# First attention: one in four copies of turned probabilities out of PSUM on ScalarE instead of VectorE

### Which function is being tuned?

```python
q1, q2 = (q[..., :DH], q[..., DH:])
k1, k2 = (k[..., :DH], k[..., DH:])
s1 = jnp.einsum('bhqd,bhkd->bhqk', q1, k1) * SCALE + attn_mask
s2 = jnp.einsum('bhqd,bhkd->bhqk', q2, k2) * SCALE + attn_mask
attn = softmax(s1) - lam * softmax(s2)
out = jnp.einsum('bhqk,bhkd->bhqd', attn, v)
out = out / sqrt(mean(out * out) + EPS) * rms_scale * (1.0 - LAMBDA_INIT)
x = x + tanh(g_xattn[0]) * (out.reshape(...) @ W_o)
```

### Which lines change?

Of every four units, the copy of the fourth (unit number 3 modulo 4) is made by ScalarE, after its four exponentials of the unit three later and before its part of that unit's `task`. VectorE makes the other three. ScalarE's copies count on a semaphore of their own, `lastT_ready`; TensorE waits for it before it turns into the bank that such a copy empties, and before it multiplies by the values. The data and the arithmetic are unchanged.

```diff
+        probsT_ready, lastT_ready = sem("probsT_ready"), sem("lastT_ready")
...
             def turn(u):
                 pe.wait_ge(scaled, u + 1)
-                wait(pe, probsT_ready, u - 1)
+                if u % 4 == 1:
+                    wait(pe, lastT_ready, (u - 1) // 4)
+                else:
+                    wait(pe, probsT_ready, (u - 2) // 4 * 3 + (u - 2) % 4 + 1)
...
             def weigh(g):
-                pe.wait_ge(probsT_ready, 4 * g + 4)
+                pe.wait_ge(probsT_ready, 3 * g + 3)
+                pe.wait_ge(lastT_ready, g + 1)
...
                     last.then_inc(exp_ready, 1)
+                if 0 <= u - COPY < UNITS and (u - COPY) % 4 == 3:
+                    v = u - COPY
+                    act.wait_ge(turned, v + 1)
+                    wait(act, head_summed, v // 4 - 1)
+                    nc.scalar.activation(PT[:, v % 8].rearrange("p a b -> p (a b)"), psT[v % 2][:], ACT.Copy)\
+                        .then_inc(lastT_ready, 1)
                 for name, k in tasks(u):
                     task(name, k, psM)
...
-                if 0 <= u - COPY < UNITS:
+                if 0 <= u - COPY < UNITS and (u - COPY) % 4 != 3:
                     v = u - COPY
                     dve.wait_ge(turned, v + 1)
                     wait(dve, head_summed, v // 4 - 1)
```

More of the change, by code:

```diff
@@ L89, in differential @@
         rec_ready, coef_ready, scaled = sem("rec_ready"), sem("coef_ready"), sem("scaled")
-        turned, probsT_ready, head_summed = sem("turned"), sem("probsT_ready"), sem("head_summed")
+        turned, head_summed = sem("turned"), sem("head_summed")
+        probsT_ready, lastT_ready = sem("probsT_ready"), sem("lastT_ready")
         oT_ready, group_turned, group_done = sem("oT_ready"), sem("group_turned"), sem("group_done")
```

### Where does the old version spend its time?

The page is one execution under the profiler, slowest core; times in us unless marked ns, Lnnn a source line. Parts: engine busy times, 40 slices in busy tenths (PEclk is TensorE's granted clock), DMA queues, the critical chain, the costliest instruction groups (busy, mean ns, idle before and its releaser), DMA issues.

```text
span 1041.0 us, 21434 instructions
## 1 busy us (share of the span) xinstructions
PE 923.5 (89%) x6695; PEld 727.0 (70%) x6695; DVE 742.5 (71%) x2630; ACT 651.5 (63%) x1879; POOL 478.7 (46%) x716
## 2 busy tenths in 40 slices
PE   3689899899998836899989999979999999999998
PEld 3567777777776624688866666766777767669987
DVE  4599999999999826476532322377877778776785
ACT  2588899899988803422213433336677777787874
POOL 2267787877876645026800020337052111027994
PEclk9799999999999957999999999997999999999999
DMA  8988998998898109502213242437644354204550
GB/s 187 228 193 184 188 200 178 191 196 185 179 180 190 43 11 341 209 1 82 102 52 111 88 130 68 102 76 158 148 77 64 57 136 65 38 7 167 183 183 31
DMA packets 106110, 135.53 MB, mean 130 GB/s; under 512 B 10192, under 2 KB 79760, under 8 KB 105872
## 3 DMA queue, kind: packets, MB, share of 16 engines
q1 hardware_dynamic: 96768, 119.88, 49.4%
q0 software_dynamic: 3072, 8.39, 2.7%
q10 hardware_dynamic: 6160, 5.90, 1.6%
HBM read 79.87 MB, written 16.52 MB: 93 GB/s over the span
## 4 chain that ended last, share of the span: by engine, by line
PE 44%; POOL 5%; DVE 4%; issue 2%; ACT 1%; DMA 1%; DVEq 0%; POOLq 0%; ACTq 0%
PE r_up L1525 7%; PE r_up L836 7%; PE r_up L769 5%; PE r_up L1515 5%; PE r_spare L1468 4%; PE r_down L781 4%; PE r_down L852 3%; PE r_down L1538 3%; POOL p_own L1421 2%; POOL p_wide L1421 2%; PE r_up L1468 1%; DVE x L1005 1%; PE r_spare L828 1%; PE r_up L844 1%; PE r_spare L1475 1%
## 5 line engine op out<-in xcount | busy, mean ns | idle before, releaser
L412 ACT ACTIVATE d_Z<-d_Z,d_negmax 128x256 f32<-128x256 f32 x512 | 253.4, 498 | 46.7 <-DVE d_negmax L498 45.5
L498 DVE CUSTOM_DVE_ANT_0 d_Z<-d_scores,d_bias 128x256 f32<-128x256 f32 x512 | 191.1, 410 | 13.8 <-DMA d_bias<-in_mask_full 7.3
L240 POOL TENSOR_SCALAR d_second<-d_Z,d_coef,minus_lambda 128x256 f32<-128x256 f32 x256 | 142.7, 567 | 34.5 <-PE d_turned L327 23.4
L325 PE MATMUL d_turned<-ident,d_Z 128*128 128x128 f32 x512 | 129.6, 292 | 1.6 <-POOL d_second L240 1.6
L1720 ACT ACTIVATE p_Z<-p_Z,p_small 128x256 f32<-128x256 f32 x256 | 114.9, 500 | 18.6 <-DVE p_small L1883 17.7
L327 PE MATMUL d_turned<-ident,d_second 128*128 128x128 f32 x512 | 122.6, 278 | 0.0
L1883 DVE CUSTOM_DVE_ANT_0 p_Z<-r_up,p_bias 128x256 f32<-128x256 f32 x256 | 97.1, 418 | 11.7 <-PE r_up L1515 11.7
L315 PE MATMUL d_scores<-d_k_st,d_q_st 48*128 48x256 f32 x512 | 65.4, 335 | 42.4 <-DVE d_negmax L498 34.2
L412 ACT ACTIVATION_READ_ACCUMULATOR d_Z<-d_Z,d_negmax 128x1 f32 x512 | 96.8, 189 | 0.0
L769 PE MATMUL r_up<-r_xT,r_Wup 128*128 128x512 f32 x384 | 91.9, 395 | 5.3 <-POOL r_Wdown L685 5.3
L1525 PE MATMUL r_up<-ident,p_Z 128*128 128x128 f32 x512 | 85.3, 290 | 9.4 <-issue 7.7
(11 more groups left out here) (249 smaller groups left out, 2089.2 us busy)
## 6 DMA issues: line engine op xcount, KB each, us to landing
d_bias<-in_mask_full SPq DMA_DIRECT2D x64, 512.0 KB, 7.1
d_k_st<-d_k_src SPq DMA_DIRECT2D x96, 128.0 KB, 5.6
d_q_st<-d_q_src SPq DMA_DIRECT2D x96, 128.0 KB, 6.7
p_own_raw<-in_L_ffn_w SPq DMA_DIRECT2D x10, 1024.0 KB, 7.3
p_wide<-p_k_src SPq DMA_DIRECT2D x48, 128.0 KB, 4.2
p_wide<-p_q_src SPq DMA_DIRECT2D x48, 128.0 KB, 4.3
p_PT<-in_L_ffn_w SPq DMA_DIRECT2D x6, 1024.0 KB, 6.2
r_slots<-r_zeros SPq DMA_DIRECT2D x1, 4992.0 KB, 15.9
```

What stands on the lines that cost most here:

```text
L240: last = nc.gpsimd.tensor_scalar(second[:, v % 2, q, :], Z[:, v % 4, 1, q, :], coef[:, v % 4, q:q + 1], mem["minus_lambda"][:, v % H:v % H ...
L325: nc.tensor.matmul(out, Z[:, u % 4, 0, q, k * P:(k + 1) * P], ident[:], is_transpose=True, start=True, stop=False)
L412: last = nc.scalar.activation(Z[:, u % 4, m, q, :], Z[:, u % 4, m, q, :], ACT.Exp, bias=negmax[:, u % 4, m, q:q + 1], scale=-1.0, accum_ou ...
L498: nc.vector.tensor_tensor_reduce(Z[:, u % 4, m, q, :], psS[u % 2][m][:, q * S:(q + 1) * S], bias[:, u % MASKS, q, :], -1.0, FLT_MAX, ALU.a ...
```

### How long did it take before?

| | before |
|---|---|
| time, median of 3 runs (lowest to highest) | 1046.78 us (1044.95 to 1047.44) |
| profiled execution: its own time | 1042.71 us |
| profiled execution: span | 1041.0 us |
| busy: TensorE / VectorE / ScalarE / GpSimd | 923.5 / 742.5 / 651.5 / 478.7 us |
| mean granted clock of TensorE | 0.959 of full speed |

### Did it help?

New time over old: 1.0037, so close to no change.

| | before | with the change |
|---|---|---|
| time, median of 18 runs (lowest to highest) | 1045.81 us (1040.08 to 1048.63) | 1049.23 us (1046.46 to 1051.87) |
| ratio, with its 95% interval | | 1.0037 (1.0024 to 1.0051) |
| profiled execution: its own time, span | 1042.71 us, 1041.0 us | 1049.56 us, 1047.8 us |
| first instruction of ScalarE behind the first attention | 390.32 us | 392.18 us |

The kernel is slower by 3.4 us. The two profiled executions differ by 6.8 us, but only 1.86 us of that had come about when the first attention was over; the rest came in stages whose code is the same (over all the traces of this study that remainder lies between 650.7 and 655.6 us). The medians decide the size, the traces the mechanism.

A forecast was written before the change was run, and what follows sets the result against it. VectorE was taken as the bound of the first attention, with ScalarE next; of 22 us taken off VectorE, ScalarE leaves some 14, about half is lost, and 6 to 7 us reach the end: 1040 us, range 1033 to 1047.

The forecast's parts named there:

- VectorE is the bound, so 0.68 us in four units come free: First attention, steady stretch: VectorE busy 49.91 and 49.94 of 50 us; 32 copies of 0.68 us leave it, 22 us.
- ScalarE leaves 0.45 us per four units: First attention: ScalarE's roughly 9.2 busy us in four units become about 9.8, the next bound; some 14 us gained over 32.
- About half of the 14 us is lost to loose buffering: First attention: reciprocals waiting for exponentials, bunched ScalarE evictions and the unsaturated opening 50 to 100 us leave 6 to 7 us.
- The other side: First attention: ScalarE's bunched evictions hold VectorE's reciprocal 0.2 us more per four units than VectorE gains; about 1053 us, slower 0.10.

### Why was the prediction wrong?

The prediction was 1040 us (1033 to 1047), faster with a chance of 0.75; measured were 1049.23 against 1045.81 us, slower by 0.37% (0.24 to 0.51%).

- **Main cause.** The copy was taken out of short units of VectorE and put into units in which ScalarE has a projection to evict anyway. VectorE makes the reciprocals of one unit between the second and third of its four row passes (mask and row minimum) of the next, so it can be only half a unit ahead of ScalarE's exponentials. In the unit of the fourth copy VectorE had 2.04 or 2.37 us of work; without the copy it has 1.44 or 1.77, arrives early, and waits. ScalarE took 2.46 us there from its first exponential to the first of the next unit, with a projection's eviction in between; with the copy it takes 2.93. With the third copy moved instead, taken from units of 3.17, 2.84, 4.16 and 2.89 us and put where ScalarE has only exponentials, the kernel took 1033.29 us, 14.0 us less than the 1047.32 us of the kernel before beside it.

- **"VectorE is the bound, so 0.68 us in four units come free": right on the bound, wrong on what follows.** VectorE was busy for 99.8% of the stretch, as read. In 16 units of the steady part its four copies do fall away, 2.41 us by the distances between starts (0.60 us each; a copy's 0.68 us overlap the instruction behind it). But in front of its reciprocals the distance grows by 2.76 us, and in front of the second halves of three evictions, whose first half ScalarE now makes later, by 0.60 us. That is 0.95 us lost in 16 units; 40.74 became 41.73 us. With the copy left out altogether, so that ScalarE's work stayed as it was, the kernel took 1043.36 us: it won only 4.0 us of the 19 us that VectorE was spared.

- **"ScalarE leaves 0.45 us per four units": this is the step that failed.** It set ScalarE's idle time of four units against the copy of one, as if the idle time were one pool. (The room was even larger than the sum had it: from start to start the copy took 0.48 us of ScalarE, not 0.59.) In the kernel before, 3.47 of the 3.68 us for which ScalarE waits for VectorE's row minima in 16 units lie right behind the exponentials of the units in which the third copy is made, one unit ahead of the place that the copy was given. So that idle time is still there in the change (17.6 us in 200, before 18.4). With one more activation put in that place alone, and nothing taken from VectorE, the kernel took 1056.55 us, 9.2 us more. With the third copy the same load went into the idle places, and ScalarE's waits for row minima in that stretch fell from 18.4 to 0.8 us. The Trainium skill, on its page Perfetto Trace Analysis, section Identifying the Most-Contended Engine, says to find the engine of highest occupancy and to optimize it first. Here that was VectorE, and whether relieving it paid was decided by the units from which the work was taken and into which it was put.

- **"About half of the 14 us is lost to loose buffering": named, but mis-sized.** The text gave the very cause, the reciprocal that waits for the unit before and the two evictions in one unit of ScalarE, and then a loss of half the gain without working it out along the units. The whole gain went, and 3.4 us more.

- **The other side was right in kind.** It had ScalarE's bunched evictions hold the reciprocal by 0.2 us per four units more than VectorE gains, at a chance of 0.10 and 1053 us. The steady part shows 0.25 us per four units (0.99 in 16). In the traces the end came lower because the last 16 units and the drain win 3.5 us. ScalarE has no projections of a coming batch to evict there, which fits the cause above, but TensorE's clock differs there too (0.78 before, 0.86 after), so that gain shows nothing by itself.

- **The parts and the whole.** With the copy left out the kernel is 4.0 us faster, with one more activation on ScalarE 9.2 us slower, together 5.2 us slower; the change is 3.4 us slower (2.5 to 5.3). The intervals of the two parts are wide (0.7 to 4.8 us faster, 5.8 to 12.5 us slower): the sum agrees, and shows no more than that.

What stays open: how much of the loss inside the stage is TensorE's clock. The trace of the change has one drop in the steady part (granted clock 0.66 from 190 to 195 us), in a batch of 42.50 us beside 41.66 us for one at full clock; the kernel before has none between 118 and 322 us. One trace of each doesn't tell how often that happens. The times of single runs do go with the clock: the kernel before took 1047.74 to 1048.78 us in six runs with a mean of 0.954 over the whole kernel, and 1041.22 to 1045.04 us in five runs with 0.961 to 0.964. But the mean over all runs is 0.958 for both kernels, and the change lies an estimated 3.3 us above a straight line of time by clock through the 17 runs of the kernel before that were made beside the experiments, so the mean clock doesn't explain that it is slower. Of the four copies only the third and the fourth were tried on ScalarE; the first and the second were not.

### What carries over to other kernels?

In a pipeline of in-order engines that exchange work in every unit, an engine's idle share is no pool: before moving work, write down for each position of the repeating pattern how long each engine takes there, take from a long unit of the full engine, and put where the receiver waits. Look for the instruction that ties the two together (here a reciprocal in the middle of the next unit): it says by how much an early engine can run ahead, and so how much of a saving it keeps. When a move is lost in such a pattern, shift it by one position before giving it up; here that one step was worth 16 us.

### What did the runs show of the hardware?

ScalarE's copy of 128x512 float32 out of PSUM took 575 ns, VectorE's 682 ns, so for this shape ScalarE was the quicker of the two; the same activation from SBUF to SBUF took 617 ns. The Trainium skill, on its page VectorE: DVE Perf Modes, in the section on the TRN2 errata, gives ScalarE at 1.2 GHz a fixed 172 cycles out of PSUM and 224 out of SBUF, plus the elements of a row over a mode factor. With a factor of 1, 512 elements come to an estimate of 570 and 613 ns. For these two copies the traces agree.

TensorE's granted clock fell from the level of 2.4 GHz towards that of 1.2 GHz in the midst of the stage. In the kernel of the change it was 0.66 as a mean from 190 to 195 us, though TensorE was busy for 46.6 of the 50 us around (150 to 200); TensorE had stood for 1.31 us before the scores at 189.32, behind 0.56 us at 187.37. With the third copy on ScalarE, TensorE was busy for 47.7 to 48.5 us of every 50, and the clock was 1.00 from 100 to 300 us. But it was 1.00 there in the kernel before as well, with TensorE busy for 45.6 to 47.2 us of every 50 and waits before scores of up to 1.3 us. What sets the drop apart isn't shown.
